# A mixture of experts in another order on TensorE: gate and up of the next batch first, turned inner rows and down products a batch later

## What was changed

TensorE's loop runs one iteration more, and each iteration n now does: gate and up of n + 1, rows of n + 2 turned, inner rows of n turned, down products of n - 1. VectorE's loop multiplies n + 1 ahead of its copy of n, and adds shared results of n - 1. ScalarE's loop keeps and stores results one iteration later. Two waits are new on TensorE: ahead of gate and up of batch 1 for all keys of the routing (bank 5 holds their ranks until then), and ahead of each `block_tables` step for the copy of the inner rows just turned, which lie in the same bank.

```diff
--- before.py
+++ after.py
@@ -736,6 +736,8 @@
                         pe.wait_ge(s_tab, HALVES + 1)
                     if m >= 0:
                         offsets[m] = registers(pe, tabW, m * NB, NB, (E0 - 1) * WROW)
+                    if n == 1:
+                        pe.wait_ge(s_key, GROUPS)
                     for h in range(2):
                         if n > 1:
                             pe.wait_ge(b_h, 2 * (n - 2) + h + 1)
@@ -779,12 +781,13 @@
                 turn_rows(0)
                 gate_up(0)
                 turn_rows(1)
-                for n in range(NBT):
-                    turn_hidden(n)
+                for n in range(NBT + 1):
                     if n + 1 < NBT: gate_up(n + 1)
                     if n + 2 < NBT: turn_rows(n + 2)
-                    down(n)
+                    if n < NBT: turn_hidden(n)
+                    if n: down(n - 1)
                     if TABLES_AT <= n < TABLES_AT + 4:
+                        pe.wait_ge(b_htc, n + 1)
                         block_tables(n - TABLES_AT)
 
             def late_experts():
@@ -999,11 +1002,11 @@
                 copy_rows(0)
                 gate(0)
                 copy_rows(1)
-                for n in range(NBT):
+                for n in range(NBT + 1):
                     if n + 1 < NBT: gate(n + 1)
                     if n + 2 < NBT: copy_rows(n + 2)
-                    if n >= SHB: keep_rows(n - SHB)
-                    if n > SHB: store_rows(n - SHB - 1)
+                    if n > SHB: keep_rows(n - 1 - SHB)
+                    if n > SHB + 1: store_rows(n - SHB - 2)
                 store_rows(RTB - 1)
 
             def late_experts():
@@ -1507,12 +1510,12 @@
                                              ALU.mult, ALU.mult).then_inc(s_norm, 1)
 
                 hidden(0)
-                for n in range(NBT):
-                    copy_hidden(n)
+                for n in range(NBT + 1):
                     if n + 1 < NBT: hidden(n + 1)
+                    if n < NBT: copy_hidden(n)
                     m = n - SHB
-                    if m < 0:
-                        add_shared(n)
+                    if 0 < n <= SHB:
+                        add_shared(n - 1)
                     if TABLES_AT <= n < TABLES_AT + 4:
                         block_tables(n - TABLES_AT)
                     if FIRST_SHIFT <= n < FIRST_SHIFT + 4:
```

## The program it belongs to

```python
def _mlp(x, gw, uw, dw):
    return jax.nn.silu(x @ gw.T) * (x @ uw.T) @ dw.T
...
rw = _route(x, gate_w, gate_bias)      # 8 of 64 experts for each token, by groups
expert_out = jax.vmap(lambda gw_, uw_, dw_: _mlp(x, gw_, uw_, dw_))(Wg, Wu, Wd)
routed = jnp.einsum('eth,te->th', expert_out, rw)
shared = _mlp(x, Sg, Su, Sd)           # an expert of inner width 176 for every token
out = (routed + shared).reshape(B, S, H)
```

## The kernel as it stood

| what | value |
|---|---|
| median of 3 runs | 1228.86 us (1228.23 to 1237.3) |
| profiled execution | 1228.1 us; its trace spans 1226.3 us |
| TensorE, matmuls busy | 968.1 us (79%) |
| VectorE, GpSimd, ScalarE busy | 741.0, 675.9, 600.2 us |
| first mixture | about 290 to 668 us of the span |
| granted clock of TensorE, mean | 0.875 of full speed |

### Its profile

How to read it: one execution, slowest core, us unless ns; L and a number is a source line. 1 busy time by engine, 2 the same in 40 slices (tenths; PEclk the granted TensorE clock), 3 DMA queues, 4 the chain that set the end, 5 groups by cost and what they waited for, 6 DMA issues and landing times.

```text
span 1226.3 us, 27918 instructions
## 1 busy us (share of the span) xinstructions
PE 968.1 (79%) x8822; PEld 830.1 (68%) x8822; DVE 741.0 (60%) x2638; ACT 600.2 (49%) x1497; POOL 675.9 (55%) x749
## 2 busy tenths in 40 slices
PE   2888889855899999999896357977678778999930
PEld 1666666643699989988896136765556557999930
DVE  3678888866677778655555336567666554334422
ACT  1566666622245545545553143645445535666610
POOL 1106777777777750277555556767767643005445
PEclk9999999966999999999998556668778878999965
DMA  6434666523547765677665222332222112223322
GB/s 184 109 87 118 181 195 175 149 66 103 155 148 216 219 197 161 183 206 207 195 196 161 75 63 75 84 95 77 53 56 83 40 53 69 79 78 109 100 71 66
DMA packets 251184, 151.47 MB, mean 124 GB/s; under 512 B 56179, under 2 KB 236579, under 8 KB 251043
## 3 DMA queue, kind: packets, MB, share of 16 engines
q1 hardware_dynamic: 164706, 68.91, 20.5%
q0 software_dynamic: 20480, 41.98, 11.7%
q10 hardware_dynamic: 65856, 38.81, 10.8%
HBM read 77.24 MB, written 72.35 MB: 122 GB/s over the span
## 4 chain that ended last, share of the span: by engine, by line
PE 51%; DVE 17%; POOL 11%; issue 7%; ACT 6%; DMA 6%; SPq 1%; POOLq 0%; DVEq 0%; ACTq 0%
PE bank L747 6%; PE bank L813 6%; PE bank L823 6%; DVE x L1539 6%; PE bank L775 5%; DMA expert_results<-arena 5%; PE bank L557 4%; PE bank L570 3%; PE bank L762 3%; POOL expert_rows L1619 2%; POOL late_rows L1655 2%; PE bank L729 2%; PE bank L586 2%; PE bank L535 2%; POOL expert_rows L1641 2%
## 5 line engine op out<-in xcount | busy, mean ns | idle before, releaser
L1619 POOL DMA_INDIRECT expert_rows<-xn2T,slot x256 | 250.8, 980 | 88.6 <-issue 82.9
L1634 POOL DMA_INDIRECT xn2T<-expert_results,slot x128 | 122.5, 957 | 131.6 <-DMA expert_results<-arena 61.0
L1634 POOL DMA_INDIRECT late_rows<-expert_results,slot x128 | 123.9, 968 | 48.0 <-issue 36.3
L557 PE MATMUL bank<-cst,work 128*128 128x128 f32 x512 | 96.3, 318 | 51.4 <-ACT sg L943 43.1
L747 PE MATMUL bank<-wexp,arena 128*128 x768 | 135.1, 319 | 0.0
L1655 POOL DMA_INDIRECT late_rows<-expert_results,slot1y x64 | 62.2, 972 | 128.4 <-DMA expert_results<-yb 99.4
L890 ACT ACTIVATE work<-bank 128x512 f32<-128x512 f32 x128 | 76.6, 598 | 96.2 <-PE bank L557 94.4
L775 PE MATMUL bank<-wexp,arena 88*128 x768 | 106.3, 281 | 17.1 <-DVE arena L1457 13.3
L747 PEld LDWEIGHTS bank<-wexp,arena 128*128 128x128 f32 x768 | 114.6, 190 | 5.1 <-issue 1.2
L1022 ACT ACTIVATE arena<-bank,wcopy 128x128 f32<-128x128 f32 x320 | 91.3, 368 | 51.8 <-PE bank L813 51.8
L985 ACT ACTIVATE arena<-bank 128x176 f32<-128x176 f32 x224 | 69.3, 317 | 92.8 <-PE bank L747 52.2
(11 more groups left out here) (207 smaller groups left out, 2118.3 us busy)
## 6 DMA issues: line engine op xcount, KB each, us to landing
arena<-expert_rows SPq DMA_DIRECT2D x384, 64.0 KB
expert_results<-arena ACTq DMA_DIRECT2D x96, 256.0 KB
expert_rows<-zero SPq DMA_DIRECT2D x288, 64.0 KB
arena<-in_ctxT ACTq DMA_DIRECT2D x32, 256.0 KB
expert_rows<-xn2T,slot POOLq DMA_INDIRECT x320
xg<-expert_rows SPq DMA_DIRECT2D x80, 64.0 KB
expert_results<-yb ACTq DMA_DIRECT2D x20, 256.0 KB
wx<-in_mix SPq DMA_DIRECT2D x16, 256.0 KB
```

The source lines that it names most:

```text
L557: mm = pe.transpose(w[:, bb * P:(bb + 1) * P], work[:, u, bb * P:(bb + 1) * P], ident)
L1619: pool.indirect_dma_start(xs, bass.IndirectOffsetOnAxis(ap=slot[:, t, k:k + 1], axis=0), xn2all[:, t, :].bitcast(I32), None).then_inc(s_sc ...
L1634: pool.indirect_dma_start(yg[h][:, t // 2 % 2, t % 2, k, :].bitcast(I32), None, ys, bass.IndirectOffsetOnAxis(ap=slot[:, t, k:k + 1], axis ...
```

## A guess before measuring

TensorE sets the pace, so only its idle time can be won: 9.6 us in routed batches, 5.5 in the shared stage and 0.7 at the end make 15.8 off 1228.1, rounded to 1212.5, range 1206 to 1222.

## On the chip

Faster: a run takes 1.1% less time than it did.

The changed kernel took **1220.16 us**, the median of 11 runs (1210.62 to 1224.13), against 1228.97 for the kernel before, run beside it 11 times (1224.11 to 1238.15): a ratio of 0.9891, 95% interval 0.9854 to 0.9929.

What follows compares the result with a forecast made beforehand.

Steps and rivals of the forecast that it cites:

- Copies of inner rows, 18.9 removed: Routed batches: down products waiting behind VectorE's late copies in 40 places cost 18.9 us, which the new order removes.
- The floor of 3.05: Routed batches: an undisturbed batch takes 3.05 us in the old order and still does in the new.
- the register load: Rival, 4%: loading gate and up's block offsets on TensorE is no longer hidden, adds 0.33 us per batch, giving 1244.
- Stores, 13.5 left: Routed batches: ScalarE's stores longer than a batch delay the next keep, leaving 13.5 us of stalls in the new order.
- the allowance: Routed batches: lateness of a keep that costs TensorE nothing, 1.0 us in the old order and 0.5 in the new.
- the carried sum: Lateness carried through all 96 store times, TensorE waiting for what exceeds the allowance: 12.2 us in the new order.
- The step that failed: Routed stretch: of 23.1 us of stalls only 13.5 of late stores stay, so 9.6 gained, bounds 3.9 and 12.1.
- The shared stage, 5.5 with its start: Shared batches: 2.0 us from table building, 3.2 from the key shift, some 0.3 from a sooner start.
- The end, 0.7: End of the stage: work moved behind the last gate and up leaves 0.7 us net gain, from 0 to 1.4.
- The rival that stores take it back: Rival, 24%: stores grow by 0.2 us or collide with combining; routed stretch gains only 3 to 4, giving 1220.
- Stores within the batch: Rival, 8%: long stores fall where combining used to collide, allowance over 0.6; routed gain 14 to 15, giving 1207.
- The signs: Right: routed stretch 300 to 306 us, TensorE's stalls ahead of gate and up; wrong: median store over 2.8.

Runs made afterwards that it cites:

- changed_again: The changed kernel run again without any edit, for the second profile: 1217.61 us, ratio 0.9906.
- old_order_store_at_once: The kernel before, in its old order, with each store issued right behind the keep of its own rows: 1220.66 us, ratio 0.9959.
- old_order_both: The kernel before, old order, with stores issued right behind their keeps and each combining cut in two halves two batches apart: 1217.67 us, ratio 0.9912.

## Review

### Why the prediction was right, and where a step was off

The sum of 15.8 us stands against 14.2 in the profiled executions and lands on 1212.5 where 1213.95 was measured. But of the 14.2 only 12.3 are shown to be the change's; the second profile has 14.1 (5.5 + 7.8 + 0.8). So part of the closeness is luck. The median came out 7.7 above the forecast, inside the range; 1.5 of that is the sum's, and the rest is the long second attention of six of the eleven runs, for which the prediction had no term. That the range, set for other reasons, reaches so far is luck too.

- **Copies of inner rows, 18.9 removed: the mechanism right, the size a little high.** They are gone behind weight picks and behind combining alike, and nothing of them moved to the turning of inner rows (0.3 us in one place). But a batch was some 0.06 us less late than the idle time ahead of its down products (1.13 against 1.19 behind a combining, in the old order with stores at once), so the 40 places made the stretch 16.8 us longer and not 18.9, and what the prediction called "some 4" for stores was nearer to 6.
- **The floor of 3.05: right.** The shortest and the median batch of the changed kernel's first profile are 3.05, so the register load did not come into the open, and that rival falls.
- **Stores, 13.5 left: the size right, its working not.** Removing the store waits shows 17.4 - 3.7 = 13.7, or 11.7 by the second profile (14.7 and 12.3 without the 25th batch). But the allowance is about 0.85 us and not 0.5: the keep above was 2.30 late and gate and up 1.48. The prediction put the recorded lengths behind one another, 0.60 for the keep and 0.64 for two gates. Behind a late keep each of these starts before the record of the one ahead has ended (0.52 for both gates), so that the copy starts 0.89 after the keep and not 1.24; an undisturbed one starts 1.72 after it. On the other side the stores got longer with the pace (mean 3.01 against 2.92; 17 of 3.4 us and more against 15), and the pattern of 30 batches came again only in part (6 of 11 long stores have another one 30 batches on, where nearly all had before). On these stores the carried sum gives 17.8 with 0.5 allowed and 14.1 with 0.85; on those of the second profile 13.7 and 10.2. Two errors of opposite sign.
- **The step that failed** is that nothing but stores was left in the routed stretch (9.6 gained; 5.7 and 7.8 measured). 3.7 us stay when no store is waited for, and the largest piece is 1.9 us for the rows of the 25th batch (0.8 and 1.2 in the changed kernel's own profiles). The prediction counted SyncE's row loads only at the start of the stage, and did not look at what else stands in that queue; with the nine small loads spread, 1.3 us are left. Some 2 of the 3.9 us that the first profile's gain falls short are this, and some 2 are the copies that cost 16.8 and not 18.9.
- **The shared stage, 5.5 with its start: 5.8.** The four batches of the key shift, 15.2 us in the earlier trace rows, take 335.49 - 324.35 = 11.1: 4.1 won, where 3.2 were forecast with 1 left; the loads stay at 0.97 and the granted clock is 0.95 against 0.92. That leaves 1.7 for the tables and the sooner start, where 2.0 and 0.3 were forecast. Of the four added waits for a copy the first shows by far the most, 1.03 and not 0.2, since no down product runs in the first iteration to hide it. Weight loads of after:

```profile
297.64 0.14 PEld L701 LDWEIGHTS bank<-ones,total 128*64 128x64 bf16 x2 [1.03 <-DVE arena L1460]
...
324.35 0.97 PEld L774 LDWEIGHTS bank<-wexp,arena 88*128 88x128 f32 x8
...
335.49 0.97 PEld L774 LDWEIGHTS bank<-wexp,arena 88*128 88x128 f32 x8
```

- **The end, 0.7: 0.8.** The last combining now starts 2.70 us after gate and up of the last batch, where the earlier trace rows have 2.1, by the copy that goes ahead of it; the 1.4 of turning and down products outweighs that:

```profile
646.87 1.19 PEld L749 LDWEIGHTS bank<-wexp,arena 128*128 128x128 f32 x8
...
649.57 3.05 DVE L1542 SCALAR_TENSOR_TENSOR x<-xn2T,wk,x 128x128 f32<-128x128 f32 x8
```

- **The rival that stores take it back** was right that stores lengthen, by 0.1 and not by 0.2, and the routed stretch of the first profile (5.7 gained) lies between it and the forecast. Its 1220 is near the median, but by another cause. *Stores within the batch* had the allowance right (over 0.6) and the stores wrong.
- **The signs.** The routed stretch of the first profile, 307.2, lies outside the 300 to 306 that were to show the prediction right; the second's 305.1 lies inside, but its median store, 2.83, is over the 2.8 that was to show it wrong. And the idle time was to stand ahead of gate and up. In the first profile more of it stands ahead of the down products (14.3 us, 2.9 of them the last one's, against 4.6): a late keep holds their one bank, before the late copy of turned rows holds gate and up.

What stays open in part: why every sixth store or so takes 3.4 to 5.3 us where the median is 2.8. The experiments only take away the wait for it. The traces show what the long stores go with: loads of instructions. The page of the changed kernel's profile lists them as queues of their own, this one with the larger packets (packets, MB, share of the DMA engines):

```profile
q8 instruction: 76, 1.25, 0.5%
```

Each packet has 16 KB, and 22 of them fall into the routed stretch, one every 14 us, which take 0.9 to 2.0 us each. (In the kernel before seven of them go by in some 100 us, about as long as 30 batches, the pattern that the prediction saw.) Of the 17 long stores 14 have such a packet between issue and landing, though only 26 of all 96 stores have one; in the second profile it is 15 of 15, in the kernel before 15 of 15, in all eleven profiles 161 of 189. That the packet itself is what holds up the store is not shown: no run takes it away.

### What to carry to other kernels

A reorder that gives one engine's late steps more room shows at once what was hidden behind them: here removing 17 us of stalls went with late stores that cost 12 to 15 us instead of some 6, so look for the queue that is next before counting the gain. A store issued an iteration after its data takes that long from one of two buffers; issuing it right behind its data was worth 12 to 15 us of the routed stretch in the new order, about twice what the reorder won there by itself, and some 6 in the old one. Loads for a later stage belong one by one between the loads of the running one: in a row they made one batch late in all ten profiles that had them so.

### What the runs showed that was not expected

The program after the mixture has two lengths, whatever the order of the mixture: 558.4 to 561.2 us in eight profiled executions, 570.5 to 572.5 in three (changed_again, old_order_store_at_once, old_order_both). In the first two of these three and in the changed kernel's first profile the second attention runs alike up to some 315 us past the last combining; then the last steps of its scores take 10 us more. From 965 to 1000 us the granted clock is 0.73 in the changed kernel's first profile and 0.50, its lower level of 1.2 GHz, throughout that stretch in its second (columns as in the earlier trace rows):

```profile
965.00:1000.00 35.00, 25.29 (x284) 20.15 (x284) 19.23 (x98) 14.51 (x37) 16.54 (x20) 0.73 0.16 48
```

```profile
965.00:1000.00 35.00, 31.39 (x265) 24.75 (x263) 15.39 (x74) 12.72 (x32) 11.14 (x14) 0.50 0.13 39
```

TensorE is busy longer there for fewer matmuls (31.4 us for 265 against 25.3 for 284). From 310 to 330 us past the last combining the granted clock is 0.94 or more in all eight short executions and 0.50 in all three long ones; what makes it fall sooner in these is open. The kernel before itself was profiled only with the short one. A change worth 14 us in the traces can so look like 9 by medians; the stage's own times show it whole.
